# The feed-forward gates as one fp32 matmul per tile of x, in place of three fp16 products of split halves

## The chip, the cores and the metric

The kernel runs on one core of a Trainium2 chip. The metric is the device time of one execution in microseconds (us); lower is better. On the core, TensorE (PE in the profile) does matmuls, VectorE (DVE), ScalarE (ACT) and GpSimd (POOL) work on tiles in SBUF, and DMA queues move data between HBM and SBUF. The engines run side by side and wait for one another through semaphores that the kernel writes out by hand.

## The reference

The input `x` is 16 sequences of 256 tokens of width 2048. The reference is four residual steps: an autocorrelation attention against a second input, a feed-forward layer with routed low-rank additions, a channel attention with top-k masks of the second input, and a router over 64 expert biases. The change concerns the second step only:

```python
def _L0_ffn_ref(hidden_states, W, b, A, B, gate_w, gate_b):
    RANKS = (8, 16, 32, 64)
    out = jnp.einsum('bsd,od->bso', hidden_states, W) + b
    x = hidden_states.reshape(-1, d_in)
    scores = x @ gate_w.T + gate_b
    ...
    lora_outputs = jnp.stack([x @ A[:r, :].T @ B[:, :r].T for r in RANKS], axis=1)
    sel = jnp.take_along_axis(lora_outputs, selected[:, :, None], axis=1)
...
x = x + _L0_ffn_ref(_layernorm(x, axis=-1), L0_ffn_W, L0_ffn_b, L0_ffn_A, L0_ffn_B, L0_ffn_gate_w, L0_ffn_gate_b)
```

`gate_w` has 4 rows and `A` has 64, each of width 2048. `W` is 2048 by 2048.

## The kernel before, in words

The program runs in stages. The attention stage fills the first 1,215 us or so and works in fp32. The feed-forward stage (`ffn_phase`) follows, to about 2,830 us. A last stage does gates of the channel attention and the experts. A stage for exact masks lies between them and is skipped when the masks found in the feed-forward stage are already exact.

The feed-forward stage takes the 16 sequences two at a time, so there are 8 pairs `i` of T = 512 tokens each. A pair's `x` lies in SBUF as 16 tiles (KT) of 128 channels by 512 tokens in fp32, in `xr[i % 2]` (called `x_first` and `xr` in the profile, since the first of the two buffers has a name of its own). ACT casts it to fp16 halves: `xh` is x in fp16, and DVE and POOL write the remainder `x - xh` to `xl`, also fp16. `W` arrives split in the same way, into `wq`.

PE does for each pair 16 output tiles `o`. One output tile is `main(i, o)` (L1055): 16 tiles k by three products (x high by W high, x high by W low, x low by W high), 48 fp16 matmuls of 512 columns into one of four PSUM buffers `acc`. `correct(i, s, o)` (L1095, L1096) adds two more matmuls with the low-rank and LayerNorm terms. DVE then takes the tile out of PSUM in `take` (L1715, L1717), which also makes the buffer free: `main` of a tile waits until the tile four before it has been taken. So PE and DVE are tied to one another by four buffers.

The gates of a pair are one more small product. `g32` holds 70 columns (GC) for each of the 16 tiles k: 64 rows of `A`, 4 of `gate_w`, a column of ones (which sums x) and a column of weight sums. In the kernel before they too are split, into `gh` and `gl` in fp16, scaled by 64, and `gates(i)` runs 3 x 16 = 48 fp16 matmuls into `ps_g`:

```python
for x, g in ((xh, gh), (xh, gl), (xl, gh)):
    mm = pe.matmul(ps_g[0:GC, :], g[:, k, :], x[:, k, :], ...)
```

What hangs on the gates runs through four engines. ACT copies `ps_g` to `gates_sb` (L1224). PE transposes it in `tokens` (L1122, L1124) after output tile 1. DVE forms the variance, the choice of rank and the low-rank values (L1512 to L1567), with a square root on ACT (L1230). PE then spreads these over rows in `corrections` (L1129, L1144, L1146), inside output tile 3, ACT copies the rows to `ar_a` and `ar_b` (L1236 to L1241), and only then can PE `correct` output tile 0, inside tile 3 as well (L1095, L1096), and DVE take it.

The order on PE is written out by hand. For pairs 1 to 7 the gates stand between output tiles 0 and 1. For pair 0, where the tables are set up first, they stand between tiles 1 and 2. On DVE and ACT, between these steps, runs the search for the top-k masks of the second input: ACT counts signs (L1283), DVE moves a guess (L1588, L1591) and picks the last values (L1606 to L1629).

The setup of pair 0 makes the tables. `g32` lies in the memory of the tile `sq`. DVE subtracts a mean from it (L1455), ACT casts it to `gh` (L1414), DVE writes `gl` (L1468), and DVE and ACT make `aug_a` and `aug_b`, the tables for `correct`.

Of the kernel before, what the change touches and what calls it, by code (L numbers as in the profile page):

```python
# [20 lines left out]
FP16 = mybir.dt.float16  # L21
BF16 = mybir.dt.bfloat16
UINT8 = mybir.dt.uint8
ACT = mybir.ActivationFunctionType
AX = mybir.AxisListType
P = 128
EPS = 1e-5
W_SCALE = 64.0
# [743 lines left out]
def ffn_phase(nc, x1, x1_squares, w_split, w_sums, w_cols, loraT, bias, gateT, gate_b, ctxT, ident_d, xn3, rows3, means3, masks, feat, keep, bad, flag, gate_tiles, gate_in, conv_w, gamma, beta, x_first, c_first, x_in_first, c_in, sums_out):  # L772
# [6 lines left out]


    NPAIR, _, KT, T = x1.shape
    L = T // 2
    D = KT * P
# [4 lines left out]
    GC = R + NG + 2  # L788
# [7 lines left out]
    NCH, CK = 4, KT // 4  # L796
# [19 lines left out]
    sb = lambda name, shape, dt=FP32: stack.enter_context(nc.sbuf_tensor(name, shape, dt))  # L816
    sems = []

    def sem(name):
        sems.append(nc.alloc_semaphore(name))  # L820
        return sems[-1]
    with stack:
        xr = [x_first, sb("xr1", [P, KT, T])]
        xh, xl = sb("xh", [P, KT, T], FP16), sb("xl", [P, KT, T], FP16)
        sq = sb("sq", [P, CK, T])
        g32 = sq[:].rearrange("p k t -> p (k t)")[:, 0:KT * GC].rearrange("p (k r) -> p k r", k=KT)
        ws = [sb(f"wq{i}", [P, KT // WQ, 2, P], FP16) for i in range(WR)]
        mk = [sb(f"mk{i}", [P, KT, T], UINT8) for i in range(2)]
        ct = [c_first[:, i, :] for i in range(CR)]
# [8 lines left out]
        kept, wrong = sb("kept", [P, UNITS]), sb("wrong", [P, 1])  # L838
        signs, unused = sb("signs", [P, GT, T], BF16), [sb(f"unused{i}", [P, L], BF16) for i in range(2)]
        aug_a, aug_b = sb("aug_a", [P, OT * P], FP16), sb("aug_b", [P, OT * P], FP16)  # L840
        gh, gl = sb("gh", [P, KT, GC], FP16), sb("gl", [P, KT, GC], FP16)
        gmean = sb("gmean", [P, GC])
        wc = sb("w_cols_in", [P, KT // 2, OT // OG, 2])
        wcs, wsum = sb("w_sums_in", [P, OT, w_sums.shape[1] // OT]), sb("w_sums_col", [P, OT])
# [10 lines left out]
        gsb = sb("gates_sb", [GC, T])  # L855
# [14 lines left out]
        ps_t, ps_r, ps_g, ps_b = (stack.enter_context(nc.psum_tensor(n, [P, 512], FP32)) for n in ("ps_t", "ps_r", "ps_g", "ps_b"))  # L870
# [4 lines left out]
        x_in = [x_in_first, [sem(f"x1_in1_{c}") for c in range(NCH)]]  # L875
        w_in = [sem(f"w_in{i}") for i in range(WR)]
        x_out = [[sem(f"xn3_out{i}_{c}") for c in range(NCH)] for i in range(2)]
        m_out = [sem(f"mask_out{i}") for i in range(2)]
        (k_in, spread_ok, wcs_ok, wsum_mm, cw_ok, gsum_mm, gmean_ok, gc_ok, g_hi, g_lo, bs_ok, bs_mm, bsum_ok, aug_hi, s_hi, aug_ok, id_ok, r_in, k_set, hi_ok, lo_ok, low2_ok, sq_ok, part_ok, sqsum_ok, fold_ok,
         g_mm, gsb_ok, t_mm, tok_ok, var2_ok, std2, rt_ok, rb_mm, r2_ok, sc_ok, low_ok, ready_ok, low_t, arhs_ok, w_used, out_mm, ev_ok, x2_ok,  # L880
         st3_mm, std3, r3t_ok, rb3_mm, r3_ok, xn3_ok, cmax_ok, smax_ok, csum_ok, xsum_ok,
         feat_ok, row_out, flag_mm, flag_ok, bn_ok, std_ok, guess_ok, off_ok, sign_ok, fin_ok, cut_ok, top_ok, kth_ok, mask_ok, bad_ok) = map(sem, (
             "k2_in", "w_sums_spread", "w_sums_ok", "w_sums_mm", "w_cols_ok", "gsum_mm", "gmean_ok", "g_centred", "g_hi", "g_lo", "lora_sum_ok", "lora_sum_mm", "lora_sums_ok", "aug_hi", "s_hi", "aug_ok", "ident16_ok", "red2_in", "k2_set", "x_hi", "x_lo", "x_lo2", "sq_ok", "part_ok", "sqsum_ok", "sq_fold",
             "g_mm", "gates_sb_ok", "tokens_mm", "token_ok", "var2_ok", "std2", "rstd2_ok", "r2_mm", "r2_ok", "sc_ok", "low_ok", "arhs_ready", "low_t", "arhs_ok", "w_used", "out_mm", "ev_ok", "x2_ok",
             "st3_mm", "std3", "rstd3_ok", "r3_mm", "r3_ok", "xn3_ok", "cmax_ok", "smax_ok", "csum_ok", "xsum_ok",
             "feat_ok", "row_out", "flag_mm", "flag_ok", "bn_ok", "std_ok", "guess_ok", "off_ok", "sign_ok", "fin_ok", "cut_ok", "top_ok", "kth_ok", "mask_ok", "bad_ok"))
# [146 lines left out]
        def _(pe):  # L1033
# [64 lines left out]
            def gates(i):  # L1098

                if first(i):  # L1100
                    pe.wait_ge(g_lo, 1)
                    pe.wait_ge(aug_ok, 1)
                else:
                    pe.wait_ge(arhs_ok, 2 * i)
                for k in range(KT):
                    for x, g in ((xh, gh), (xh, gl), (xl, gh)):
                        mm = pe.matmul(ps_g[0:GC, :], g[:, k, :], x[:, k, :], start=k == 0 and x is xh and g is gh, stop=k == KT - 1 and x is xl)
                mm.then_inc(g_mm, 1)

            def tokens(i):  # L1110
# [92 lines left out]
        def _(act):  # L1203
            lora = xr[1][:, OT // OG:2 * OT // OG, :].rearrange("p c n -> p (c n)")
            def square(at, src, c):
                if isinstance(at, int) and at == 0:
                    act.wait_ge(g_lo, 1)
                else:
                    act.wait_ge(part_ok, at)
                act.activation(sq[:], src[:, c * CK:(c + 1) * CK, :], ACT.Square).then_inc(sq_ok, 1)  # L1210

# [8 lines left out]
            def gates(i):  # L1220
                act.wait_ge(g_mm, i + 1)
                if not first(i):
                    act.wait_ge(t_mm, i)
                act.activation(gsb[:], ps_g[0:GC, :], ACT.Copy, scale=1.0 / W_SCALE).then_inc(gsb_ok, 1)  # L1224

            def deviation2(i):
                act.wait_ge(var2_ok, i + 1)
# [119 lines left out]
            def step(i, s, u, o):  # L1347
# [14 lines left out]
                if o == 14 and not is_last(i):  # L1362
                    deviation2(i + 1)
                    act.wait_ge(x2_ok, OT * (i + 1))
                    square(square_at(i, NCH - 1), xr[s], NCH - 1)
                for im, _, _, om in masked[:1]:
                    mask_second(im, om)
                if o == 13 and not is_last(i):
                    gates(i + 1)
# [40 lines left out]
            mask_slope(0, 0)  # L1410
            mask_second(0, 0)
            act.wait_ge(k_in, N_IN)
            act.wait_ge(gc_ok, 2)
            act.activation(gh[:], g32, ACT.Copy, scale=W_SCALE).then_inc(g_hi, 1)  # L1414
            act.activation(aug_a[:], lora, ACT.Copy, scale=W_SCALE).then_inc(aug_hi, 1)
            act.activation(aug_b[0:R, :], lora[0:R, :], ACT.Copy, scale=W_SCALE).then_inc(aug_hi, 1)
            mask_first(0, 1)
# [13 lines left out]
        def _(dve):  # L1431
# [19 lines left out]
            def setup_sums():  # L1451
                dve.wait_ge(gsum_mm, 1)
                dve.tensor_scalar(gmean[:], ps_t[:, 0:GC], 1.0 / D, None, ALU.mult).then_inc(gmean_ok, 1)
                dve.wait_ge(gmean_ok, 1)
                dve.tensor_tensor(g32, g32, gmean[:].unsqueeze(1).broadcast_to([P, KT, GC]), ALU.subtract).then_inc(gc_ok, 1)  # L1455
                dve.wait_ge(gc_ok, 1)
                dve.memset(g32[:, :, XS], 1.0).then_inc(gc_ok, 1)
                dve.wait_ge(k_set, N_SET)
                for c in range(OT // OG):
                    n = slice(c * T, (c + 1) * T)  # L1460
                    dve.wait_ge(wsum_mm, c + 1)
                    dve.tensor_scalar(aug_b[MH:ML + 1, n], w_rows[c][MH:ML + 1, :], -1.0, None, ALU.mult).then_inc(s_hi, 1)
                    dve.tensor_scalar(aug_b[SL:SL + 1, n], w_rows[c][SL:SL + 1, :], -1.0, None, ALU.mult).then_inc(s_hi, 1)
                    dve.wait_ge(s_hi, 2 * c + 2)
                    dve.scalar_tensor_tensor(aug_b[SL:SL + 1, n], w_rows[c][SL:SL + 1, :], -1.0, aug_b[SL:SL + 1, n], ALU.mult, ALU.subtract).then_inc(aug_ok, 1)
                    if c == 0:
                        dve.wait_ge(g_hi, 1)
                        dve.scalar_tensor_tensor(gl[:], g32, W_SCALE, gh[:], ALU.mult, ALU.subtract).then_inc(g_lo, 1)  # L1468
                dve.wait_ge(bs_mm, 1)
                dve.tensor_copy(bsum[:], ps_r[:, 0:R]).then_inc(bsum_ok, 1)  # L1470
                dve.tensor_scalar(bmean[:], ps_r[:, R:R + 1], 1.0 / D, None, ALU.mult).then_inc(bsum_ok, 1)
                dve.wait_ge(aug_hi, 1)
                dve.scalar_tensor_tensor(aug_a[R:P, :], lora[R:P, :], W_SCALE, aug_a[R:P, :], ALU.mult, ALU.subtract).then_inc(aug_ok, 1)
# [1114 lines left out]
```

## Time and profile before

| what | value |
|---|---|
| median of 3 runs | 3251.5 us (3251.45 to 3252.09) |
| span of the profiled execution | 3248.4 us |
| granted TensorE clock, mean | 0.973 of full speed |
| PE busy | 2953.1 us, 91% |
| DVE busy | 2740.0 us, 84% |
| ACT busy | 2257.7 us, 70% |
| POOL busy | 1580.1 us, 49% |

The span is the time from the first to the last instruction of the profiled execution. The median lies 3.1 us above it, which is what the runs have around the span. Busy shares are averages over stages whose limits differ, so they have to be read stage by stage. Matmul records overlap: a record's length is its latency, and the pace of a row of matmuls is the distance between the starts of its records.

### The profile page before, as it was taken

Reading aid. Unit: us, or ns where it says so; the run is one execution under the profiler, and the core shown is the slowest. Engines: PE = TensorE matmul, PEld = TensorE weight load, DVE = VectorE, ACT = ScalarE, POOL = GpSimd, SP = SyncE. Lnnn points to the kernel's source line nnn. Section 1 sums busy time; section 2 is a strip of 40 time slices with the busy share of each in tenths; the row PEclk is TensorE's granted clock in tenths of the full one; section 3 lists DMA queues with packets and bytes.
Section 4 is the critical chain, followed back from the end, with each engine's and each line's share of the span. In section 5 each row is a group of like instructions: output and inputs, shape, how many; then the busy total and the mean of one; then the engine's idle time right before and its main releaser. Section 6 shows DMA issues by size and latency. Waiting matters only on the chain. (4 is left out here: it accounts for less than half of the span.)

```text
span 3248.4 us, 46726 instructions
## 1 busy us (share of the span) xinstructions
PE 2953.1 (91%) x12946; PEld 1590.3 (49%) x12946; DVE 2740.0 (84%) x7152; ACT 2257.7 (70%) x5939; POOL 1580.1 (49%) x1161
## 2 busy tenths in 40 slices
PE   5999999999999996999999999999999999838886
PEld 3666666666666664444444444444444444412322
DVE  4999999999999996676887979788796978778996
ACT  6878888888887862665675857667585765468773
POOL 5889989989999993001212112121211212005776
PEclk8999999999999998999999999999999999959997
DMA  5555555555555545254564737456473744453664
GB/s 187 175 180 158 164 176 165 157 175 173 157 168 180 159 121 178 76 163 124 172 163 135 223 93 204 146 161 177 131 213 104 203 149 128 110 201 143 244 249 167
DMA packets 272039, 532.17 MB, mean 164 GB/s; under 512 B 32664, under 2 KB 132760, under 8 KB 248992
## 3 DMA queue, kind: packets, MB, share of 16 engines
q1 hardware_dynamic: 245600, 422.17, 41.8%
q10 hardware_dynamic: 15168, 71.34, 7.6%
q0 software_dynamic: 11008, 35.66, 3.3%
q8 instruction: 103, 1.69, 0.2%
q14 instruction: 160, 1.31, 0.1%
HBM read 401.07 MB, written 128.02 MB: 163 GB/s over the span
## 5 line engine op out<-in xcount | busy, mean ns | idle before, releaser
L1055 PE MATMUL acc<-xh,wq 128*128 128x512 f16 x4096 | 1203.4, 380 | 44.8 <-DMA wq<-w_split 16.1
L1055 PE MATMUL acc<-xl,wq 128*128 128x512 f16 x2048 | 757.6, 379 | 0.0
L1283 ACT ACTIVATE unused<-c_first,minus_guess 128x256 bf16<-128x256 f32 x1024 | 505.2, 494 | 281.9 <-DVE minus_guess L1591 221.4
L1055 PEld LDWEIGHTS acc<-xh,wq 128*128 128x128 f16 x4096 | 399.6, 98 | 529.6 <-DVE x_first L1717 21.5
L984 POOL DMA_DIRECT2D c_first<-ctx_pairs x120 | 66.6, 556 | 857.9 <-DVE mk L1642 847.6
L1055 PEld LDWEIGHTS acc<-xl,wq 128*128 128x128 f16 x2048 | 200.6, 98 | 242.5 <-issue 1.4
L439 PEld LDWEIGHTS bu<-m_iz,zf 128*128 128x128 f32 x2048 | 278.9, 191 | 50.3 <-issue 35.6
L439 PE MATMUL bu<-m_iz,zf 128*128 128x128 f32 (+2 forms) x2048 | 293.0, 301 | 5.5 <-DVE zf L640 5.5
L458 PE MATMUL bx<-m_ic,pf 128*128 128x256 f32 x1024 | 241.5, 390 | 35.8 <-POOL pf L343 35.8
L458 PEld LDWEIGHTS bx<-m_ic,pf 128*128 128x128 f32 x1024 | 193.1, 194 | 72.1 <-POOL pf L343 47.5
L1265 ACT ACTIVATE unread<-cf 128x256 bf16<-128x256 f32 x256 | 106.1, 415 | 129.3 <-DVE feat_pair L1690 97.3
L1283 ACT ACTIVATION_READ_ACCUMULATOR unused<-c_first,minus_guess 128x1 f32 x1024 | 191.3, 187 | 0.0
L279 POOL TENSOR_TENSOR zf<-prod_e 128x1024 f32<-128x1024 f32 x62 | 146.6, 2364 | 88.2 <-DVE prod_e L634 88.2
L343 POOL TENSOR_TENSOR pf<-prod_q 128x512 f32<-128x512 f32 x128 | 160.2, 1274 | 8.6 <-DVE prod_q L705 8.6
L2096 POOL TENSOR_TENSOR ost<-x,a 128x1024 f32<-128x1024 f32 x64 | 149.5, 2366 | 11.2 <-ACT a L2320 11.2
L279 POOL TENSOR_TENSOR zf<-prod_o 128x1024 f32<-128x1024 f32 x62 | 146.4, 2362 | 0.0
L399 PE MATMUL by<-ce,m_e 128*128 128x512 f32 x256 | 122.2, 600 | 20.2 <-POOL ce L319 20.2
L2102 POOL TENSOR_TENSOR sq<-sq 128x1024 f32<-128x1024 f32 x32 | 75.5, 2360 | 129.0 <-DVE c_parts L2476 67.6
L997 POOL TENSOR_TENSOR x_first<-x_first,r 128x1024 f32<-128x1024 f32 x32 | 75.3, 2354 | 124.5 <-ACT r L1255 120.8
L2276 ACT ACTIVATE gc<-mk,att 128x256 f32<-128x256 uint8 x256 | 128.9, 587 | 2.3 <-DVE att L2382 2.1
L1283 ACT ACTIVATE signs<-c_first,minus_guess 128x256 bf16<-128x256 f32 x256 | 126.0, 494 | 5.9 <-DVE minus_guess L1591 5.9
L570 ACT ACTIVATE kf<-by 128x512 f32<-128x512 f32 x64 | 38.2, 597 | 132.1 <-PE by L399 132.1
(355 smaller groups left out, 7054.1 us busy)
## 6 DMA issues: line engine op xcount, KB each, us to landing
wq<-w_split SPq DMA_DIRECT2D x512, 256.0 KB, 3.2
c_first<-ctx SPq DMA_DIRECT2D x64, 512.0 KB, 6.7
xt<-xT SPq DMA_DIRECT2D x64, 512.0 KB, 6.4
x_pairs<-xo SPq DMA_DIRECT2D x64, 512.0 KB, 3.3
c_first<-ctx_pairs POOLq DMA_DIRECT2D x128, 256.0 KB, 4.9
x<-xn_pairs SPq DMA_DIRECT2D x32, 1024.0 KB, 5.4
out_pairs<-ost SPq DMA_DIRECT2D x32, 1024.0 KB, 5.0
x_first<-x SPq DMA_DIRECT2D x15, 2048.0 KB, 7.7
```

What stands on the lines that cost most here:

```text
L279: pool.tensor_tensor(out, v[:, :, 0, :], v[:, :, 1, :], ALU.add).then_inc(added, 1)
L343: pool.tensor_tensor(pf[(k - AFTER_F) % 2][:, a, :], pq[:, 2 * a, :], pq[:, 2 * a + 1, :], ALU.add).then_inc(p_sum, 1)
L399: mm = pe.matmul(out[:, m, :], mats[:, m, :], src[:, first if m == 0 else 1, :], start=True, stop=True)
L439: mm = pe.matmul(bu[:, j // 2, (j % 2) * L + c0:(j % 2) * L + c1], zf[s][:, a, j * P:(j + 1) * P], m_iz[:, a, c0:c1], start=a == 1 and j % ...
L458: mm = pe.matmul(bx[:, j // 2, (j % 2) * L:(j % 2 + 1) * L], pf[s][:, a, j * P:(j + 1) * P], m_ic[:, a, :], start=a == 0, stop=a == TT - 1)
L997: pool.tensor_tensor(v, v, r3[:].unsqueeze(1).broadcast_to([P, 2, T]), ALU.mult).then_inc(xn3_ok, 1)
L1055: return pe.matmul(acc[b][:], ws[(WQ * o + k // CK) % WR][:, k % CK, a, :], x[:, k, :], start=start, stop=False)
L1265: act.activation(unread[:, 0, :], cf[n % 4][:], ACT.Copy, accum_out=fp[:, 1, n % 2, n // 2:n // 2 + 1]).then_inc(csum_ok, 1)
L1283: act.activation(signs[:, u // 2, t] if n == COUNTS - 1 else unused[u % 2][:], ct[k % CR][:, t], ACT.Sign, bias=guess[q % 2][:, u:u + 1], ...
L2096: pool.tensor_tensor(ost[c][:, h % CH * HK:(h % CH + 1) * HK, :], xr[s][:, h * HK:(h + 1) * HK, :], a1[s][:].unsqueeze(1).broadcast_to([P, ...
L2102: pool.tensor_tensor(v[:, 0:HK, :], v[:, 0:HK, :], v[:, HK:CK, :], ALU.add).then_inc(half_ok, 1)
L2276: g = act.activation(gc[c][:, k - c * CK, t], mk[s][:, k, t], ACT.Identity, bias=att[:, 1, k % 2, bass.ds(b, 1), k // 2], scale=att[:, 0, ...
```

## The change

`gates(i)` multiplies the fp32 tiles of x directly by the fp32 table: 16 matmuls instead of 48. The halves `gh` and `gl` and the two instructions that make them go, with their semaphores. `g32` gets memory of its own, as large as that of the two halves together. ACT's copy of `ps_g` no longer divides by 64. PE waits for the table (`gc_ok`) in place of `gl`, and for the loads of x.

```diff
-        g32 = sq[:].rearrange("p k t -> p (k t)")[:, 0:KT * GC].rearrange("p (k r) -> p k r", k=KT)
+        g32 = sb("g32", [P, KT, GC])
...
-        gh, gl = sb("gh", [P, KT, GC], FP16), sb("gl", [P, KT, GC], FP16)
...
                 if first(i):
-                    pe.wait_ge(g_lo, 1)
+                    pe.wait_ge(gc_ok, 2)
                     pe.wait_ge(aug_ok, 1)
                 else:
                     pe.wait_ge(arhs_ok, 2 * i)
                 for k in range(KT):
-                    for x, g in ((xh, gh), (xh, gl), (xl, gh)):
-                        mm = pe.matmul(ps_g[0:GC, :], g[:, k, :], x[:, k, :], start=k == 0 and x is xh and g is gh, stop=k == KT - 1 and x is xl)
+                    if k % CK == 0:
+                        pe.wait_ge(x_in[i % 2][k // CK], 16 * (i // 2 + 1))
+                    mm = pe.matmul(ps_g[0:GC, :], g32[:, k, :], xr[i % 2][:, k, :], start=k == 0, stop=k == KT - 1)
                 mm.then_inc(g_mm, 1)
...
-                if isinstance(at, int) and at == 0:
-                    act.wait_ge(g_lo, 1)
-                else:
+                if at:
                     act.wait_ge(part_ok, at)
...
-                act.activation(gsb[:], ps_g[0:GC, :], ACT.Copy, scale=1.0 / W_SCALE).then_inc(gsb_ok, 1)
+                act.activation(gsb[:], ps_g[0:GC, :], ACT.Copy).then_inc(gsb_ok, 1)
...
-            act.wait_ge(gc_ok, 2)
-            act.activation(gh[:], g32, ACT.Copy, scale=W_SCALE).then_inc(g_hi, 1)
...
-                    if c == 0:
-                        dve.wait_ge(g_hi, 1)
-                        dve.scalar_tensor_tensor(gl[:], g32, W_SCALE, gh[:], ALU.mult, ALU.subtract).then_inc(g_lo, 1)
```

The instructions on PE at the gates of pair 0, at the end of output tile 1. Before, three products for each tile k, of which the first tile's stand here and which come 16 times:

```order
L1055 MATMUL acc<-xl,wq 128x512
L1055 MATMUL acc<-xh,wq 128x512 x2
L1055 MATMUL acc<-xl,wq 128x512
L1107 MATMUL ps_g<-xh,gh 70x512
L1107 MATMUL ps_g<-xh,gl 70x512
L1107 MATMUL ps_g<-xl,gh 70x512
```

The same place after the change, where `g` is `g32` without its number and line numbers have moved by one:

```order
L1054 MATMUL acc<-xl,wq 128x512
L1054 MATMUL acc<-xh,wq 128x512 x2
L1054 MATMUL acc<-xl,wq 128x512
L1107 MATMUL ps_g<-x_first,g 70x512 x16
L1054 MATMUL acc<-xh,wq 128x512 x2
```

Forty-eight rows became sixteen, at the same place between two output tiles, and the moving operand is now the fp32 tile of x.

The instructions on ACT in the setup of pair 0, before (`gh` is the scaled high half of the table, `unused,above` are the sign counts, eight to a count):

```order
L1337 ACTIVATE slope<-st 128x8
L1283 ACTIVATE unused,above<-c_first,minus_guess 128x256 x8
L1414 ACTIVATE gh<-sq 128x1120
L1415 ACTIVATE aug_a<-xr 128x2048
L1416 ACTIVATE aug_b<-xr 64x2048
L1283 ACTIVATE unused,above<-c_first,minus_guess 128x256 x16
L1224 ACTIVATE gates_sb<-ps_g 70x512
```

The same place after:

```order
L1335 ACTIVATE slope<-st 128x8
L1281 ACTIVATE unused,above<-c_first,minus_guess 128x256 x8
L1411 ACTIVATE aug_a<-xr 128x2048
L1412 ACTIVATE aug_b<-xr 64x2048
L1281 ACTIVATE unused,above<-c_first,minus_guess 128x256 x16
L1222 ACTIVATE gates_sb<-ps_g 70x512
```

Only the cast to `gh` is gone, and with it ACT's wait for the centred table. On DVE the one instruction that wrote `gl` (L1468) is gone from among those that write `aug_b`; nothing else moves on either engine.

## Rows read from the trace of the kernel before

**Rows 1.** Stages of the span: busy time of each engine, granted clock

```profile
0.00:1215.00 1215.00, 1108.72 (x4688) 741.93 (x4689) 1117.57 (x2539) 962.82 (x1758) 1069.06 (x817) 0.99 0.53 166
1330.00:2810.00 1480.00, 1451.36 (x6885) 678.05 (x6884) 1190.02 (x3781) 974.46 (x3579) 255.22 (x190) 1.00 0.54 156
```

**Rows 2.** Timeline of PE, gates of pair 1 and their ends

```profile
1500.76 0.38 PE L1107 MATMUL ps_g<-xh,gh 128*70 128x512 f16 x1
1500.97 0.38 PE L1107 MATMUL ps_g<-xh,gl 128*70 128x512 f16 x1
...
1510.90 0.38 PE L1107 MATMUL ps_g<-xl,gh 128*70 128x512 f16 x1
1511.12 0.59 PE L1055 MATMUL acc<-xh,wq 128*128 128x512 f16 x2
```

**Rows 3.** Waits in the feed-forward stage: engine, line, releaser, us, times, longest

```profile
DVE acc L1715 <- PE acc L1096: 37.4, 7, 5.4
DVE mean L1512 <- PE ps_t L1124: 17.4, 7, 2.5
ACT r L1236 <- PE ps_r L1129: 48.9, 8, 6.7
```

**Rows 4.** Timelines of PE and DVE in pair 2: gates, take, waits

```profile
1691.27 0.38 PE L1107 MATMUL ps_g<-xh,gh 128*70 128x512 f16 x1
...
1732.54 0.70 DVE L1715 TENSOR_TENSOR acc<-acc,r 128x512 f32<-128x512 f32 x1 [5.39 <-PE acc L1096]
...
1803.64 0.61 PE L1055 MATMUL acc<-xh,wq 128*128 128x512 f16 x2 [0.16 <-DVE x_first L1717]
1815.85 0.60 PE L1055 MATMUL acc<-xh,wq 128*128 128x512 f16 x2 [1.24 <-DVE x_first L1717]
1850.11 0.60 PE L1055 MATMUL acc<-xh,wq 128*128 128x512 f16 x2 [1.72 <-DVE x_first L1717]
```

**Rows 5.** Timeline of PE: fp32 matmuls of 512 columns, attention stage

```profile
616.75 1.88 PE L399 MATMUL bx<-c_first,m_e 128*128 128x512 f32 x4
618.47 1.88 PE L399 MATMUL by<-ce,m_e 128*128 128x512 f32 x4
620.18 1.88 PE L399 MATMUL bz<-ce,m_o 128*128 128x512 f32 x4
621.90 3.34 PE L439 MATMUL bu<-m_iz,zf 128*128 128x256 f32 x21
```

**Rows 6.** Line L2178, expert stage: records, ns min/median/max, forms

```profile
L2178 PEld LDWEIGHTS lw<-x,rt x256: 134/138/237, 2908.7 to 3199.4; 128*66 128x66 f32 x128
L2178 PE MATMUL lw<-x,rt x256: 590/592/1066, 2908.8 to 3199.9; 128*66 128x512 f32 x128
```

**Rows 7.** Timeline of PE around a row of L2178

```profile
2927.08 5.31 PE L2178 MATMUL lw<-x,rt 128*66 128x512 f32 x12
2932.32 1.12 PE L2156 MATMUL dev<-s,ones 1*128 1x512 f32 x2
```

**Rows 8.** Timelines of DVE, ACT and PE in pair 0

```profile
1310.69 0.07 DVE L1457 MEMSET sq<- 128x16 f32 x1
1312.98 1.32 DVE L1468 SCALAR_TENSOR_TENSOR gl<-sq,gh 128x1120 f16<-128x1120 f32 x1
1310.86 1.14 ACT L1414 ACTIVATE gh<-sq 128x1120 f16<-128x1120 f32 x1 [2.15 <-DVE sq L1457]
1315.93 0.38 PE L1107 MATMUL ps_g<-xh,gh 128*70 128x512 f16 x1
...
1326.08 0.38 PE L1107 MATMUL ps_g<-xl,gh 128*70 128x512 f16 x1
1327.86 0.57 ACT L1224 ACTIVATE gates_sb<-ps_g 70x512 f32<-70x512 f32 x1
1348.38 0.38 PE L1096 MATMUL acc<-ar_b,aug_b 128*128 128x512 f16 x1
1349.17 0.68 DVE L1715 TENSOR_TENSOR acc<-acc,r 128x512 f32<-128x512 f32 x1
1367.95 1.03 PE L1055 MATMUL acc<-xh,wq 128*128 128x512 f16 x2 [5.82 <-DVE x_first L1717]
```

**Rows 9.** Line L1717 (the end of `take`): who waited for it, us, times

```profile
  PEld acc L1055: 40.1, 24
  PE acc L1055: 28.6, 19
```

More of the change, by code:

```diff
@@ L878, in ffn_phase @@
         m_out = [sem(f"mask_out{i}") for i in range(2)]
-        (k_in, spread_ok, wcs_ok, wsum_mm, cw_ok, gsum_mm, gmean_ok, gc_ok, g_hi, g_lo, bs_ok, bs_mm, bsum_ok, aug_hi, s_hi, aug_ok, id_ok, r_in, k_set, hi_ok, lo_ok, low2_ok, sq_ok, part_ok, sqsum_ok, fold_ok,
+        (k_in, spread_ok, wcs_ok, wsum_mm, cw_ok, gsum_mm, gmean_ok, gc_ok, bs_ok, bs_mm, bsum_ok, aug_hi, s_hi, aug_ok, id_ok, r_in, k_set, hi_ok, lo_ok, low2_ok, sq_ok, part_ok, sqsum_ok, fold_ok,
          g_mm, gsb_ok, t_mm, tok_ok, var2_ok, std2, rt_ok, rb_mm, r2_ok, sc_ok, low_ok, ready_ok, low_t, arhs_ok, w_used, out_mm, ev_ok, x2_ok,
@@ L882, in ffn_phase @@
          feat_ok, row_out, flag_mm, flag_ok, bn_ok, std_ok, guess_ok, off_ok, sign_ok, fin_ok, cut_ok, top_ok, kth_ok, mask_ok, bad_ok) = map(sem, (
-             "k2_in", "w_sums_spread", "w_sums_ok", "w_sums_mm", "w_cols_ok", "gsum_mm", "gmean_ok", "g_centred", "g_hi", "g_lo", "lora_sum_ok", "lora_sum_mm", "lora_sums_ok", "aug_hi", "s_hi", "aug_ok", "ident16_ok", "red2_in", "k2_set", "x_hi", "x_lo", "x_lo2", "sq_ok", "part_ok", "sqsum_ok", "sq_fold",
+             "k2_in", "w_sums_spread", "w_sums_ok", "w_sums_mm", "w_cols_ok", "gsum_mm", "gmean_ok", "g_centred", "lora_sum_ok", "lora_sum_mm", "lora_sums_ok", "aug_hi", "s_hi", "aug_ok", "ident16_ok", "red2_in", "k2_set", "x_hi", "x_lo", "x_lo2", "sq_ok", "part_ok", "sqsum_ok", "sq_fold",
              "g_mm", "gates_sb_ok", "tokens_mm", "token_ok", "var2_ok", "std2", "rstd2_ok", "r2_mm", "r2_ok", "sc_ok", "low_ok", "arhs_ready", "low_t", "arhs_ok", "w_used", "out_mm", "ev_ok", "x2_ok",
@@ L1454, in setup_sums @@
                 dve.wait_ge(gmean_ok, 1)
-                dve.tensor_tensor(g32, g32, gmean[:].unsqueeze(1).broadcast_to([P, KT, GC]), ALU.subtract).then_inc(gc_ok, 1)
+                dve.tensor_tensor(g32[:], g32[:], gmean[:].unsqueeze(1).broadcast_to([P, KT, GC]), ALU.subtract).then_inc(gc_ok, 1)
                 dve.wait_ge(gc_ok, 1)
```

## The prediction

> **What bounds the kernel now.** I read the windows by stage first, since the busy shares of the whole span mix three stages. In the feed-forward stage, where the whole change lies, PE is busy for 1451.4 of 1480 us at a granted clock of 1.00; DVE is busy for 1190 us and ACT for 974 us [rows 1]. The missing 28.6 us of PE are all waits for DVE's `take`, in 19 pieces [rows 9]. So PE is the bound there, with short stalls.
>
> Then I read who waits for whom. Once per pair, for seven of the eight pairs, DVE stands idle for 5.4 us until PE has corrected output tile 0, and ACT, once in every pair, for up to 6.7 us until PE has spread the row values [rows 3]. Both of these lie after the gates: tile 0 is corrected inside output tile 3, the gates stand between tiles 0 and 1. So the two engines that PE waits for elsewhere come to a halt behind the gates and start again from PE. This is the point to see: a delay of PE at the gates does not run into slack that DVE or ACT could take up, because both are already early there. PE's own waits come later in a pair: in pair 2 the gates start at 1691.3 us, DVE's wait for PE ends at 1732.5, and PE's waits for DVE end at 1803.6, 1815.9 and 1850.1 us [rows 4], in the stretch that begins with the tile for which DVE waited.
>
> **What is removed.** Per pair, 48 fp16 matmuls. In pair 1 the first starts at 1500.76 us and the next output tile at 1511.12 [rows 2]: 10.36 us, 0.2158 us for each, with no gap at either end. The weight loads do not show in this pace.
>
> **What is added.** Per pair, 16 fp32 matmuls of 512 columns with 70 weight columns. The trace of before has no such matmul in this stage, but it has fp32 matmuls of the same moving shape in two others.
>
> - Each leaves two records: line L2178 shows 256 records for 128 of its form, 16 in each of 8 pairs [rows 6].
> - In the attention stage three groups of four records start at 616.75, 618.47 and 620.18 us and the next one at 621.90 [rows 5]: 5.15 us for 12 records, 0.429 us each, so 0.858 us for a matmul. That is 3.98 times the fp16 pace.
> - With only 66 weight columns the pace is no better: 12 records of L2178 start at 2927.08 us and the next matmul at 2932.32 [rows 7], 0.437 us each. A narrow weight does not shorten a matmul; the weight load of such a record takes 0.138 us [rows 6] and lies under the one before.
>
> I take 0.429 us, the longer and tighter row, and keep 0.437 as the upper end, which also covers a short gap where the type changes. 32 records by 0.429 are 13.73 us. Per pair, then, PE does 13.73 - 10.36 = 3.37 us more (upper end: 13.98 - 10.36 = 3.62).
>
> The Trainium skill (FP8 and Floating Point Precision, section TensorE Precision Notes) says that true fp32 takes four passes through the array, the four products of a high and a low part of each operand. By that rule this change swaps three passes for four, drops no work but the code for it, and costs 16 more passes per pair: 16 x 0.2158 = 3.45 us, 27.6 us in all. The pace in the attention stage agrees (0.858 against 0.216 us).
>
> **Where it lands, pairs 1 to 7.** PE reaches output tile 1 later by 3.37 us. What hangs on it, in order: ACT's copy of the gates; the transposes after tile 1, for which DVE waits already (2.5 us in each of seven pairs [rows 3]), so its variance comes 3.37 us later; DVE's token steps, ACT's square root; `corrections` inside tile 3. DVE's steps from the variance to the ready low-rank values keep their distance to PE, because PE itself is 3.37 us later at tile 3. DVE's idle time ahead of `take` of tile 0 grows from 5.4 to at most 8.8 us and ACT's from 6.7 to at most 10.1. Nothing that PE later needs is made in that idle time, as each engine's order is fixed. From there on all run as before, 3.37 us later: 7 x 3.37 = 23.6 us.
>
> **Pair 0.** Here the setup gets shorter: ACT loses the cast of 1.14 us and the 2.15 us in which it waited for the centred table, DVE loses `gl`, 1.32 us [rows 8]. PE gains nothing directly: it runs output tile 1 until the gates start at 1315.93 us, and the centred table that it now waits for was complete at 1310.8 [rows 8]. PE's gates end at 1326.5 us now, and ACT, held up by sign counts that start when DVE's setup ends, copies them at 1327.86 [rows 8]. After the change the counts are done 1.3 us earlier, near 1326.5, but the gates end at 1329.8, so the copy moves by 2.0 us only. The further counts on ACT, the square root behind them and DVE's steps up to the take of tile 0 follow in one row, so DVE's own queue moves by 2.0 too. PE's last matmul for tile 0, at 1348.38 now, moves by 3.37 to 1351.75 and ends near 1352.1; DVE, which took the tile at 1349.17 when its own queue got there [rows 8], would be there near 1351.2 and waits for PE until 1352.1 or so: 3.0 us later. The long wait of PE for the take of tile 1, 5.82 us up to 1367.95 [rows 8], hangs on DVE and so ends 3.0 us later; PE arrives 3.37 later and waits a little less. Pair 0 therefore costs 3.0 us; if DVE did not have to wait, 2.0; if nothing is absorbed, 3.37.
>
> **Costed at nothing.** The new waits for the loads of x: the cast to `xh` waited for the same loads long before, and PE's own waits for `wq` inside the output tiles leave no gap in the pace. The copy without a scale is the same instruction. The memory for `g32` is that of the two halves. `square` of pair 0 no longer waits for the halves; it runs after the take of tile 3, for which PE had needed them long before.
>
> **The sum.** 23.6 + 3.0 = 26.6 us on the span of 3248.4: 3275.0. The median lies 3.1 us above that span, so 3278.1; I write 3278. With the bounds: 7 x 3.37 + 2.0 = 25.6 and 8 x 3.62 = 29.0, so 3277 to 3280.5 for this case alone.
>
> **Rivals.**
>
> - *DVE's stalls absorb it.* PE waits for DVE 28.6 us in the stage [rows 9]. If those waits were set by work that does not start from PE, each pair would give back what it can, 3.1 us in pair 2 (0.16 + 1.24 + 1.72 [rows 4]); 3.37 - 3.1 = 0.3 us would stay per pair, some 2 us, and the time would be about 3254. For it: the stalls are as large as the cost. Against it: DVE's idle 5.4 us ahead of them. Decides: whether `take` of tile 0 still waits for PE. Chance 0.05.
> - *The other side, faster: the fp32 operands go through in a single pass.* Then 16 matmuls at the fp16 pace are 3.45 us, 6.9 less than now per pair, -55 us, 3196. It turns at 0.65 us for one matmul (10.36 / 16); above that the change loses. Against it: 0.858 us on two other lines, one with 66 weight columns [rows 5 to 7]. Chance 0.02. The same notes of the skill as above name a reduced fp32 that is cut short to fewer bits without giving its time; no line of this trace shows it.
> - *The weight loads show.* If each of the 32 loads of 0.138 us stood ahead of its matmul, 4.4 us more per pair, (3.37 + 4.4) x 8 = 62 us in all, 3313. Against it: L2178 has the same shape and hides them. Chance 0.03.
> - *The granted clock falls in the fp32 stretch.* The two levels are 1.2 and 2.4 GHz; at the lower one a record takes twice as long, 13.7 us more per pair, (3.37 + 13.7) x 8 = 137 us, 3388. Against it: 0.99 granted in the attention stage, which is fp32 throughout, 1.00 here [rows 1], and no pause of PE at the gates. Chance 0.02.
>
> **How the numbers follow.** The forecast holds 0.88. The likeliest is 3278. The range goes down to 3270, where a quarter of the stalls is given back, and up to 3283, where each pair pays another half microsecond at the change of type. What can be told from no change is about 0.2%, 6.5 us. Faster comes from the single pass, with a little for a setup that matters more than I see: 0.03. Same comes from the absorbed case: 0.05. Slower is the rest: 0.92.
>
> **What would show it.** The 16 fp32 matmuls should leave 32 records at 0.429 us, 13.7 us from the first to the next output tile. From one pair's gates to the next should be 3.4 us longer. DVE's wait ahead of `take` of tile 0 should be 7 to 9 us, PE's waits for DVE in the stage still 26 to 29 us in total, the granted clock there 1.00, and the stages before and after as long as now. The prediction is wrong if the waits of PE shrink by as much as the gates grow, or if the records come at a pace other than 0.43 us.

## The result, and the profile after

| | before | after |
|---|---|---|
| median | 3251.5 us (4 runs, 3249.0 to 3252.1) | 3281.6 us (4 runs, 3279.1 to 3292.2) |
| ratio, 95% interval | | 1.0101 (1.0086 to 1.0117) |
| span of the profiled execution | 3248.4 us | 3290.4 us |

The change makes the kernel 30 us slower by the medians and 32.8 us by the ratio. The forecast was 26.6 us slower, so the direction was right and the size 3.5 us short by the medians, 6.2 by the ratio. The profiled execution of after is the longest of its four runs, 42 us of span above before; that makes its extra stalls easy to see, but their sum is not the typical cost. In every execution with both numbers the time lies some 1.8 us above the span; the 3.1 us between the median of before and its profile are these 1.8 and 1.3 us by which the profiled execution was faster than the median one.

The windows of after, first the attention stage, then the feed-forward stage to its end. Columns as in [rows 1]: length, busy time of PE, its weight loads, DVE, ACT and POOL, granted clock, DMA share, GB/s.

```profile
0.00:1215.00 1215.00, 1108.50 (x4689) 741.74 (x4690) 1117.54 (x2539) 962.37 (x1758) 1068.40 (x817) 0.99 0.54 166
1330.00:2837.00 1507.00, 1472.78 (x6736) 669.56 (x6735) 1177.66 (x3729) 971.26 (x3557) 254.85 (x190) 0.99 0.52 153
```

The attention stage is as it was [rows 1]. In the feed-forward stage PE is still the bound. The granted clock is 0.99 in place of 1.00, a small difference that the rest of this section traces to a few places.

The timeline of PE after the change, at the gates of pair 1, answers to [rows 2]:

```profile
1506.82 13.90 PE L1107 MATMUL ps_g<-xr,g 128*70 128x512 f32 x32
1520.55 0.59 PE L1054 MATMUL acc<-xh,wq 128*128 128x512 f16 x2
```

Thirty-two records run from 1506.82 to the next output tile at 1520.55: 13.73 us, 0.429 us each, as forecast to the hundredth. The two lines of the gates of the four pairs whose x lies in `x_first` show the weight loads and the matmuls, ns as minimum, median and maximum (those of the other four pairs have the same medians):

```profile
L1107 PEld LDWEIGHTS ps_g<-x_first,g x128: 142/142/142, 1318.4 to 2498.3; 128*70 128x70 f32 x128
L1107 PE MATMUL ps_g<-x_first,g x128: 592/592/593, 1318.6 to 2498.8; 128*70 128x512 f32 x128
```

The loads of 142 ns do not show in the pace, and the rival in which they did is out. These are 128 records of 64 matmuls, two for each.

The waits of DVE and ACT behind the gates in the stage after (longest at the end) answer to [rows 3]:

```profile
ACT r L1234 <- PE ps_r L1129: 56.5, 8, 7.6
DVE acc L1708 <- PE acc L1095: 46.5, 8, 6.6
DVE mean L1505 <- PE ps_t L1124: 40.8, 7, 5.9
```

The delay went into their idle time, and nothing gave it back there. The rows of pair 3, one without a further stall, show where. First three rows of before, then two of after:

```profile
1904.07 0.16 DVE L1512 TENSOR_SCALAR mean<-ps_t 128x4 f32<-128x4 f32 x1 [2.49 <-PE ps_t L1124]
...
1905.69 0.17 DVE L1588 SCALAR_TENSOR_TENSOR off<-above,slope 128x8 f32<-128x8 f32 x1 [1.06 <-ACT unused L1283]
...
1923.35 0.70 DVE L1715 TENSOR_TENSOR acc<-acc,r 128x512 f32<-128x512 f32 x1 [5.38 <-PE acc L1096]
```

```profile
1926.47 0.16 DVE L1505 TENSOR_SCALAR mean<-ps_t 128x4 f32<-128x4 f32 x1 [5.88 <-PE ps_t L1124]
1945.74 0.70 DVE L1708 TENSOR_TENSOR acc<-acc,r 128x512 f32<-128x512 f32 x1 [6.53 <-PE acc L1095]
```

DVE waits for the transposes 5.88 us instead of 2.49: the whole 3.39. So its next steps start late too, the counts of ACT are there by then (the 1.06 us are gone), and ahead of the take of tile 0 it waits 1.1 us longer than the 5.38 of before ([rows 4] has 5.39 in pair 2). From the start of the gates to that take it is 44.65 us (1901.09 to 1945.74) after and 41.28 (1882.07 to 1923.35) before: 3.37 more.

The gates of the eight pairs start, in us, at

```
before 1315.93 1500.76 1691.27 1882.07 2072.61 2263.64 2454.52 2645.04
after  1318.58 1506.82 1707.04 1901.09 2095.14 2289.24 2485.46 2679.49
```

A pair without a further stall takes 194.0 to 194.1 us after (pairs 2, 3, 4 and 6) and 190.5 to 191.0 before. Pair 1 takes 200.22 instead of 190.51 and pair 5 196.22 instead of 190.88; pair 7, up to the last-stage statistics, 193.8 instead of 186.7. Pair 1 is the largest. ACT's timeline there, first the issue of the second half of the next x in before (L1320), then the same place after the change (L1318):

```profile
1626.41 0.33 ACTq L1320 DMA_DIRECT2D x_first<-x_pairs  x1
```

```profile
1635.06 0.35 ACTq L1292 DMA_DIRECT2D xn_pairs<-x_first  x1
...
1635.93 5.57 ACTq L1318 DMA_DIRECT2D x_first<-x_pairs  x1
1641.63 0.42 ACT L1263 ACTIVATE unread<-cf 128x256 bf16<-128x256 f32 x1 [5.77 <-issue]
```

The issue takes 5.57 us in place of 0.33. ACT stands still behind it for 5.77 us, its counts come late, DVE's picks for the masks too, and with them the take that PE waits for. PE, in the same pair, first the wait of before, then that of after and what follows it:

```profile
1659.31 0.60 PE L1055 MATMUL acc<-xh,wq 128*128 128x512 f16 x2 [1.66 <-DVE xr L1717]
```

```profile
1672.60 1.03 PE L1054 MATMUL acc<-xh,wq 128*128 128x512 f16 x2 [4.25 <-DVE xr L1710]
1673.43 0.63 PE L1054 MATMUL acc<-xl,wq 128*128 128x512 f16 x1
1673.86 1.06 PE L1054 MATMUL acc<-xh,wq 128*128 128x512 f16 x2
...
1677.68 0.59 PE L1054 MATMUL acc<-xh,wq 128*128 128x512 f16 x2
```

PE waits 4.25 us where it waited 1.66 before, and then runs at the lower of its two clock levels (1.2 instead of 2.4 GHz): a group of three matmuls takes 1.27 us instead of 0.645, for four groups. The 9.71 us of pair 1 are the 3.37 of the gates, 2.6 of longer wait, 2.5 of slow matmuls and another wait of 1.23 us that was not there.

### The profile page after: what moved, and what is told of

It is laid out like the page before. It is cut to its first block and busy times, and to the rows that moved or that the text cites. A ratio compares the mean times of both kernels' runs of the same rounds, so it can differ in the third digit from the quotient of the medians.

```text
span 3290.4 us, 46473 instructions
## 1 busy us (share of the span) xinstructions
PE 2986.8 (91%) x12818; PEld 1586.5 (48%) x12818; DVE 2737.5 (83%) x7151; ACT 2257.5 (69%) x5938; POOL 1578.9 (48%) x1161
## 5 line engine op out<-in xcount | busy, mean ns | idle before, releaser
L1708 DVE TENSOR_TENSOR acc<-acc,r 128x512 f32<-128x512 f32 x128 | 88.6, 692 | 57.8 <-PE acc L1095 56.1
```

The source lines that it names most:

```text
L1708: dve.tensor_tensor(acc[o % RING][:], acc[o % RING][:], r2[:], ALU.mult).then_inc(ev_ok, 1)
```

## The experiments

Theories, as the expectations use them. A: four passes instead of three, on the engine that bounds, and some chance stalls. B: something of fp32 itself beside the number of passes. C: the setup, or the memory of the table. D: a load of PE's code that meets ACT's issue of the next x. Later, A': the fp32 form costs some 5 us outside the pairs' periods; E: the long issues, or a first result, come by chance (or belong to the fp32 gates).

**The two kernels again.** No edit.

> The kernel before once more, for its scatter and a second profile. Theory A: 3249 to 3253, now and then with a longer execution of the kind the changed kernel shows, and waits of PE for DVE that differ by some us between its two profiles. Theory B and C: waits of PE for DVE within 1 us of those in the first profile, pair by pair.

> The changed kernel once more, for more executions and a second profile. Theory A: the gates take 13.8 us in each pair, a period without a long wait of PE is 194.0 us, and the excess of the first profile (6.3 us in pair 1, 2.0 in pair 5, 3.8 in pair 7, 2.7 in the setup) lies in other pairs or is gone: span 3275 to 3282. Theory B and C: the excess is in the same places as in the first profile, the span again near 3290.

Before: 3251.2 us (ratio 1.0002, 0.9993 to 1.0011, 11 runs). After: 3283.1 (1.0097, 1.0081 to 1.0112). In the second profile of after the gates of pair 1 are again followed by the long issue and a period of 200.9 us, so this stall belongs to the program's order and is not an accident of one execution. The next one moved, from pair 5 to pair 4 (196.2 us). In before, PE's waits for DVE agree within 0.4 us in every pair from 1 to 7 between the two profiles: stalls by chance, which A expected there, do not show.

**Four fp16 products.** The kernel before with the product of the two low halves added: as many passes as fp32, without fp32.

```diff
-                    for x, g in ((xh, gh), (xh, gl), (xl, gh)):
+                    for x, g in ((xh, gh), (xh, gl), (xl, gh), (xl, gl)):
```

> The kernel before with a fourth fp16 product, low half of x by low half of the table, so 64 fp16 matmuls of 512 columns per pair in place of 48; setup and memory as before. Theory A (the cost of the change is four passes for three, and what the median shows beyond 27 us is stalls of PE by DVE that come with any shift of that size): 16 x 0.216 x 8 = 27.6 us more, and the same scatter and excess as the changed kernel, so 3278 to 3283. Theory B (fp32 operands bring stalls or a lower clock of their own): exactly 27 to 28 us more, 3279, with the small scatter of the kernel before. Theory C (the excess comes from the shorter setup): as B.

3280.5 us, 1.0091 (1.0075 to 1.0106). Its pairs take 194.0 to 194.4 us, as the unstalled ones of after. In such a pair, 16 more passes cost what fp32 costs. The Trainium skill (FP8 and Floating Point Precision, section TensorE Precision Notes) counts true fp32 as four passes; by that rule these two kernels should agree, and their periods do. B falls as far as these periods go. But no pair of this kernel's profile has a further stall: PE waits 29.3 us for `take` in the stage, against 28.6 to 29.1 in the two profiles of before. So a delay of this size alone does not bring the stalls of after, as A had it. Whether the median of the fp32 kernels (3281.6 to 3285.6 us in four runs, two of them described below) lies above 3280.5 is not shown, since the intervals overlap.

**Twelve fp32 products.** The kernel after with the last 4 of the 16 tiles of x left out of the gates, so that PE has 24 records there.

```diff
-                for k in range(KT):
+                for k in range(KT - CK):
```

> The changed kernel with the last 4 of the 16 tiles of x left out of the gates, so 12 fp32 matmuls per pair: 24 records x 0.429 = 10.3 us, the PE time that the 48 fp16 matmuls took. Theory A: within 2 us of the kernel before, 3250 to 3253. Theory B: 3 us or more above it, 3255 or later, with fp32 still there. Theory C: also 3 us or more above, and the excess lies before the gates of pair 0.

> The same kernel as f32_twelve a second time (the last 4 of the 16 tiles of x left out of the gates, so that PE has the same time for them as before). Theory A' (the fp32 form costs some 5 us that lie in no pair's period): again 3254 to 3258 us, ratio 1.001 to 1.002. Rival E (the first result was chance): within 0.05% of before, 3250 to 3252.

The first time 3256.6 us, 1.0017 (1.0008 to 1.0027), the second 3252.8, 1.0007 (0.9998 to 1.0016). The row at the gates of pair 1, of the second run:

```profile
1499.21 10.46 PE L1107 MATMUL ps_g<-xr,g 128*70 128x512 f32 x24
1509.51 0.59 PE L1054 MATMUL acc<-xh,wq 128*128 128x512 f16 x2
```

10.30 us, as much as 48 fp16 matmuls [rows 2], and periods of 190.4 to 191.0 in both profiles: with the same PE time the pairs are as long as before. That 27 of the 30 us are PE's time for the passes is shown by this run and the one above together. Whether the fp32 form costs a few microseconds beside it is not shown: one and the same kernel came out 5.8 us above before the first time, which A had not expected, and 1.8 the second, between what A' and E expected. A', in which those first 5.8 us would be a fixed cost outside the pairs, is not confirmed.

**Twelve fp32 products in pair 0 only** (the last 4 tiles of x left out there). The halves of the table are still made.

```diff
+                for k in range(KT - CK if first(i) else KT):
+                    if first(i):
+                        mm = pe.matmul(ps_g[0:GC, :], g32[:, k, :], xr[0][:, k, :], start=k == 0, stop=k == KT - CK - 1)
...
-                    act.wait_ge(g_lo, 1)
+                    act.wait_ge(g_mm, 1)
```

> The kernel before, with 12 fp32 products only at the gates of pair 0 (the last 4 tiles of x are left out there); pairs 1 to 7 keep their three fp16 products, and both halves of the table are still made. If what f32_twelve pays lies in pair 0, this kernel pays it too: 3254 to 3258. If it lies in pairs 1 to 7 or in the setup without the halves, it does not: 3250 to 3252.

3252.4 us, 1.0004 (0.9995 to 1.0013): at the same PE time, the fp32 form in pair 0 costs nothing that these runs can tell (the interval goes from 1.6 us less to 4.2 more). One pair of its profile, pair 1, took 193.3 us with PE waiting 2.75 us for DVE and half-speed matmuls behind it, in a kernel whose pairs 1 to 7 are those of before. So such a stall also comes without fp32 gates in the pair.

**The setup kept.** After, with the cast to `gh` and DVE's `gl` operation still run, into memory that is free then; the gates wait for them.

```diff
+            act.wait_ge(gc_ok, 2)
+            act.activation(spare, g32[:], ACT.Copy, scale=W_SCALE).then_inc(g_hi, 1)
...
+                        dve.scalar_tensor_tensor(spare, g32[:], W_SCALE, spare, ALU.mult, ALU.subtract).then_inc(g_lo, 1)
```

> The changed kernel with the setup of the kernel before kept: ACT still casts the table to scaled fp16 and DVE still writes the remainder, both into memory that is free then, and PE waits for them before the gates of pair 0; nothing reads them. Theory C: back by 3 us or more, to 3276 to 3279, with pair 0 and the setup as in the kernel before. Theory A and D: within 2 us of the changed kernel, 3279 to 3285.

3285.6 us, 1.0103 (1.0088 to 1.0117), the same as after within the intervals. C, in which the time would fall to 3276 to 3279, falls for the setup. The place of the table is here as in after; the twelve-product kernel has the same place, and its periods are those of before. The long issue in pair 1 is here too, 6.00 us.

**PE's code moved, in after.** 256 waits that are already reached, on PE at the end of the attention stage. They do no work but move the code behind them: the profile has 129 more records on PE than that of after.

```diff
             steps(step)
+            for _ in range(256):
+                pe.wait_ge(consts_in, 16 * N_CONST)
```

> The changed kernel with 256 waits on a semaphore that has long been reached, 128 instructions, put on PE at the end of the attention stage, where PE stands idle before the feed-forward stage. They move the times at which PE's next 256 instructions (16 KB) are loaded by some 14 us against all else. Theory D (in pair 1 such a load falls together with ACT's issue of a load of x, holds ACT for 5.6 and 6.9 us in the two profiles, and so delays DVE, then PE, some 6 us in all): that issue takes under 1 us, the period of pair 1 is 194.0 us as the others', and the time falls to 3277 to 3280. Theory A (stalls come anywhere, by chance): as the changed kernel, 3279 to 3286. Theory C (the shorter setup or the place of the table costs): as the changed kernel, and pair 1 still at 200 us.

The share of DMA time that loads of code took between 1590 and 1690 us, first in after, then in after with the waits (queue, kind: packets, MB, share of 16 engines):

```profile
q8 instruction: 3, 0.05, 0.5%
```

```profile
q8 instruction: 3, 0.05, 0.2%
```

0.5% of 100 us on 16 engines is 8 us for three loads, 0.2% is 3 us, about 1 us each. In after, then, one load was stretched by the transfers of x beside it; the reached waits moved it out of them. With them, the issue in pair 1 takes 0.33 us again, and pair 1 takes 193.8 instead of 200.2 us:

```profile
1632.59 0.33 ACTq L1320 DMA_DIRECT2D x_first<-x_pairs  x1
```

But the time stayed: 3284.4 us, 1.0097 (1.0084 to 1.0110), where D expected 3277 to 3280. In its profile pair 4 takes 196.1 us and pair 7, counted as above, 194.1, both with half-speed matmuls, and pair 6 takes 194.7. Taking away the largest stall took only a part of the excess out of the pairs (the table at the end of this section), and from the last output tile to the end this profile is 1.2 to 2.9 us longer than the three others of the fp32 kernel, which is not explained.

**One table of 128 columns.** The kernel before, with the high part (70 columns) and most of the low part (58) side by side in one fp16 table, so that two products do instead of three; the transposes join the parts. Left out are the lows of the ones column and of 11 of the 64 low-rank rows.

```diff
-                    for x, g in ((xh, gh), (xh, gl), (xl, gh)):
-                        mm = pe.matmul(ps_g[0:GC, :], g[:, k, :], x[:, k, :], ...)
+                    for x in (xh, xl):
+                        mm = pe.matmul(ps_g[:], gw[:, k, :], x[:, k, :], start=k == 0 and x is xh, stop=k == KT - 1 and x is xl)
...
-                    pe.transpose(raw[:, q, :], gsb[:, q * P:(q + 1) * P], ident[0:GC, 0:GC])
+                    pe.matmul(raw[:, q, :], gsb[:, q * P:(q + 1) * P], joined[:], start=True, stop=True)
```

> Built on the kernel before: one fp16 table of 128 columns, the 70 high ones and 58 low ones, so that two products per tile of x (high half, low half of x) do the work of three: 32 fp16 matmuls of 512 columns per pair. The low halves of the column of ones and of 11 of the 64 low-rank rows are left out. ACT copies 128 rows in place of 70, and PE adds the low rows to the high ones as it transposes them, with a matrix of 128 by 70 in place of the identity. Theory A (the time goes with the passes of PE at the gates, 0.216 us each, in every pair): 16 x 0.216 x 8 = 27.6 us less than before, 3223; if DVE's steps behind the gates become the bound, DVE's 2.5 us of waiting for the transposes cap the gain and it is 18 to 22 us, 3229 to 3233. Theory B (fp32 as such costs): also near 3223. A time above 3245 would speak against both.

3241.5 us (3235.1 to 3255.1, 8 runs), 0.9973 (0.9958 to 0.9988): faster than both, by 10 us where 27.6 were expected. Its pairs take 187.9 to 188.5 us, 2.0 to 3.0 shorter than before and not 3.45. Part of the rest is a price that the expectation left out, the joining in the transposes. The rows of pair 3, first before, then here:

```profile
1902.79 0.41 PE L1122 MATMUL ps_t<-ident,gates_sb 70*128 70x70 f32 x4
1903.04 1.00 PE L1124 MATMUL ps_t<-ones,red 128*128 128x1 f32 x8
```

```profile
1901.28 1.01 PE L1124 MATMUL ps_t<-gate_join,gates_sb 128*128 128x70 f32 x8
1902.12 1.00 PE L1126 MATMUL ps_t<-ones,red 128*128 128x1 f32 x8
```

They take 0.84 us in place of 0.25, so PE's own gain is 2.86 us per pair, 22.9 in all. Longer waits of PE for DVE take more of it, 0.8 us in pair 1. Pair 2 takes 194.4. ACT's and PE's rows there:

```profile
1812.74 5.14 ACTq L1322 DMA_DIRECT2D xr<-x_pairs  x1
1818.01 0.42 ACT L1267 ACTIVATE unread<-cf 128x256 bf16<-128x256 f32 x1 [5.34 <-issue]
```

```profile
1849.30 1.04 PE L1056 MATMUL acc<-xh,wq 128*128 128x512 f16 x2 [4.21 <-DVE x_first L1724]
```

It is the picture of pair 1 in after, in a kernel with no fp32 gates, in another pair. So this stall is not a matter of fp32.

**PE's code moved, in packed and in before.** The same reached waits: 256 in packed, 256 and 128 in before.

> The packed kernel (two fp16 products from one table of 128 columns; the lows of the ones column and of 11 of the 64 low-rank rows left out) with the same 256 reached waits. Its loads lie 0.2 to 1.6 us behind the issue in pairs 2, 3, 5 and 7; 16 us earlier they lie 5 us or more from it in every pair. Theory D: no issue longer than about 1 us, pair 2 takes 188 instead of 194.4, all periods 187 to 188.5, and the time falls by 6 to 13 us to 3228 to 3236 with less scatter than the 3235 to 3255 of the packed kernel. Rival E: as the packed kernel, 3235 to 3255 with a median near 3241.

> The kernel before with 256 waits that are already reached, at the end of PE's attention stage: no new work, but everything behind it on PE moves by about 128 instructions, so the loads of PE's code in the feed-forward stage start some 16 us earlier than they did. In the kernel before, the load that follows ACT's issue of the second half of the next x comes 14 to 21 us after that issue; 16 us earlier it would fall within a microsecond or two of it in pairs 2 to 5. Theory D (a code load that meets this issue holds ACT's queue for 5 to 7 us): in one to four of these pairs the issue takes 5 to 7 us instead of 0.33, ACT idles behind it, and the pair takes 194 to 197 us instead of 190.6; the time is 4 to 20 us above before, 3255 to 3271. Rival E (the long issues are tied to the fp32 gates or come by chance): the issues take 0.33 us, periods stay at 190.5 to 191, the time at 3250 to 3253.

> The same with 128 waits, about 64 instructions: the loads start some 8 us earlier and still fall 6 to 13 us behind the issue. Both theories: issues of 0.33 us, periods 190.5 to 191, and 3250 to 3253 us. If this one is slower as well, it is the waits themselves that cost, or the loads hurt at other places too.

Packed: 3236.6 us (3234.3 to 3238.6, 5 runs), 0.9957 (0.9944 to 0.9971), with no long issue; pair 2 takes 188.1 us. Pair 4 takes 190.2, with half-speed matmuls behind a wait of 1.98 us that is as long, and without them, in packed. The issue, and PE's wait behind it:

```profile
1811.82 0.33 ACTq L1324 DMA_DIRECT2D xr<-x_pairs  x1
```

```profile
1845.12 0.61 PE L1058 MATMUL acc<-xh,wq 128*128 128x512 f16 x2 [2.02 <-DVE x_first L1726]
```

The median is 5 us lower, just above the 3228 to 3236 that D expected, and the scatter is smaller (5 runs against 8); the intervals of the two ratios overlap, so the gain in time is not shown, only that in pair 2. This is the fastest kernel of the study, 14.5 us below before.

Before with 256: 3251.2 us (3247.8 to 3260.6, 11 runs), 1.0005 (0.9996 to 1.0014). Here D's expectation failed. The code load did move onto the transfers: in pair 5, between 2375 and 2405 us, one load takes 1.2% of 30 us on 16 engines, 5.8 us. But the issue beside it took 0.33 us, and no pair was longer:

```profile
q8 instruction: 1, 0.02, 1.2%
```

```profile
2390.16 0.33 ACTq L1322 DMA_DIRECT2D x_first<-x_pairs  x1
```

So a stretched load alone does not hold ACT. What separates the cases is which of the two starts first. In the packets of the traces, eleven loads of PE's code that took over 4 us start within 0.6 us of such an issue. In the four where the issue is long, it starts 0.35 to 0.58 us behind the load's start and ends 0.2 us behind the load's end (in after the load runs from 1635.58 to 1641.28 us, the issue from 1635.93 to 1641.50). In the other seven the issue starts between 0.43 us ahead of the load and 0.17 us behind its start, takes 0.33 us, and the pair is not longer: in pair 2 of after the issue starts at 1836.03 us and the load, of 6.6 us, at 1836.46. Here, in pair 5, the issue starts 0.17 us behind the load. No run tested this order by itself. Three of the 11 runs lie above 3256 us, against none of the 21 of before beside them; whether the issue was held in those is not known, since they have no profile. With 128: 3250.8, 1.0000 (0.9991 to 1.0009): the waits themselves cost nothing that shows.

**All profiles side by side.** Summed from the timelines of PE: the time from the first matmul of the gates of pair 0 to the last matmul of `main`, all pairs together; PE's waits for `take` in the stage; and the time that matmuls of `main` at the lower clock took beyond the usual pace, from pair 1 on. PE's own work is 8 times 3.37 us for the fp32 gates and 8 times 3.45 us for the fourth fp16 product. All in us.

| kernel (profiles) | pairs | above before | from PE's own work | waits for `take` | lower clock |
|---|---|---|---|---|---|
| before, also with 128 and 256 waits (4) | 1508.8 to 1509.7 | | | 28.6 to 29.1 | 0 |
| twelve fp32 products (2) | 1509.3, 1509.4 | 0.1, 0.2 | 0 | 29.5, 30.3 | 0 |
| four fp16 products | 1537.0 | 27.8 | 27.6 | 29.3 | 0 |
| after | 1546.9 | 37.7 | 27.0 | 34.0 | 5.8 |
| after again | 1545.9 | 36.7 | 27.0 | 33.4 | 4.8 |
| the setup kept | 1544.7 | 35.5 | 27.0 | 33.6 | 3.9 |
| after with 256 waits | 1541.1 | 31.9 | 27.0 | 30.4 | 3.3 |

In the four profiles of the fp32 kernel the excess over 27.0 us, 4.9 to 10.7, is made of longer waits and of matmuls at the lower clock behind them, within 0.4 us. Fewer products also mean less code: the profile of after has 102 loads of PE's code, that of before 103 and that with four fp16 products 104, so the loads of after fall at other places. No load of over 2 us stands in the stage in the two profiles of before, nor in that with four fp16 products.

## Why the prediction was wrong by 3.5 us

- **PE is the bound, and a delay at the gates is not absorbed:** right. The two records for each matmul were right too, but not by the reading of [rows 6]: the x128 behind the form counts records, and there only a sample of them; in the row of the gates above, the 128 records of 64 matmuls stand as x128 as well. What shows the two is 256 records for 16 matmuls in each of 8 pairs, and the 32 records after the change. The three waits behind the gates grew, and the waits of PE grew in total instead of shrinking; the absorbed case is out.
- **13.73 us for the gates, +3.37 per pair:** right to the hundredth, in all pairs without a further stall (194.0 to 194.1 against 190.5 to 191.0). The single pass and the visible weight loads are out.
- **DVE's idle ahead of the take of tile 0 at 7 to 9 us:** 6.6 at most. The place was off: most of the delay is spent one step earlier, at the transposes (2.5 to 5.9 us), and DVE does after that what it did before in the time between; in pair 3 the three waits are 5.88 + 0 + 6.53 = 12.41 us against 2.49 + 1.06 + 5.38 = 8.93, 3.5 us more.
- **Pair 0, 3.0 us:** 3.4 by the first two profiles (188.24 against 184.83). Over four profiles each it is 187.9 to 188.3 against 184.3 to 184.9, which does not tell 3.0 from 3.37, the case in which nothing is absorbed. The gates of pair 0 start between 1314.2 and 1318.6 us in the profiles of the study, whatever the kernel, so the setup's part cannot be told from chance.
- **"From there on all run as before, 3.37 us later", PE's waits at 26 to 29 us, clock 1.00:** this is the step that failed. It put at nothing what the change does to PE's waits and to the clock behind them. PE's waits for the take were 34.0 us in 20 pieces after ([rows 9] has 28.6 in 19), 30.4 to 33.6 in the three other profiles of the fp32 kernel, and the granted clock was 0.99 in the first, with 3.3 to 5.8 us lost to matmuls at the lower level in the four. The line of the end of `take` after:

```profile
  PEld acc L1054: 46.1, 25
  PE acc L1054: 34.0, 20
```

The missing term is worth 4.9 to 10.7 us in the pairs of the four profiles; the medians of those four runs lie 30.1 to 34.4 us above before, 3.5 to 7.8 more than forecast. The range had half a microsecond per pair for the change of type, which did not come (13.73 us to the hundredth), and no term for stalls; that the median of after, 3281.6, lies below its upper end of 3283 is luck, since the medians of the three other runs are 3283.1 to 3285.6 and the ratio of 1.0101 makes it 3284. The delay itself was rightly judged harmless: with four fp16 products PE is 3.45 us later per pair and its waits stay at 29.3 us. What does not stand in the prediction, not even among what it costed at nothing, is that dropping instructions from PE moves the loads of its code. In three profiles of the fp32 kernel (after, after again, the setup kept) such a load started just ahead of ACT's issue in pair 1, which was then held, and the pair took some 6 us longer; where the code was moved, pair 1 was as the others.

What stays open: the smaller stalls in pairs 4 to 7, which remain when the code is moved, have no cause shown by an experiment. In pair 5 of after the issue also took long, 2.46 us, beside a load on another queue of code (q14, 2.8 us); that is seen, not tested. Open as well is why one wait is followed by the lower clock and another of the same length is not, and why the median did not fall with the long issue gone.

## What to carry to other kernels

An fp32 matmul of 512 columns took as long here as four fp16 ones (0.858 against 0.2158 us each); where three products of split halves are precise enough, three are cheaper, and where the weight columns leave room for the low part beside the high one, two do (3.45 us of PE per pair less 0.59 for joining the parts, of which 2 to 3 came through). On an engine that bounds, multiply the change in its own time by the number of places; here that sum came to within 8 us of the medians, which moved by 30 to 34 us. Then add a margin for stalls that the new code can meet. Profiles of the kernel before do not give that margin: its four profiles with and without reached waits have no such stall. After a change, compare the periods of like stretches and look at the odd one; a stall of fixed place went away here with a shift of the code, in pair 1 of after and pair 2 of packed, though the median did not clearly follow.

## What the hardware showed beside this

- An issue of a DMA on ACT's queue took 0.33 us in most pairs and 5.1 to 6.9 us in some (1635.93, 1632.48 and 1632.97 us in three profiles of the fp32 kernel, 1812.74 in packed), and the engine's own instructions stood behind it. In these four cases the trace's packets show a 16 KB load of code on its way when the issue starts, and the issue ends 0.2 us behind it. Such a load takes about 1 us by the median and 5.4 to 7.3 us in these four, with the transfers of x around it.
- A wait of PE was followed by matmuls at the lower level, in the rows: after 4.25, 2.75 and 1.96 us (1672.60 in after, 1659.74 in the kernel with twelve products in pair 0, 2799.66 in after). Behind the usual 1.66 to 1.75 us it stayed at the upper one, and so it did behind 2.02 us in packed with the waits and behind 2.31 in after with the waits (2638.54), so the length of the wait alone does not decide it. The third of these, in pair 7 of after:

```profile
2799.66 0.61 PE L1054 MATMUL acc<-xh,wq 128*128 128x512 f16 x2 [1.96 <-DVE xr L1710]
...
2801.26 1.06 PE L1054 MATMUL acc<-xh,wq 128*128 128x512 f16 x2
```

So a stall costs more than its length here: in pair 1 of after 2.6 us of longer wait were followed by 2.5 us of slow matmuls.
